# A decoder layer on one core: one scaled copy behind each exponential, and expert probabilities fetched by a small transfer

## The diff under test

The copies of u behind the four exponentials of a state go from none, two, one, one to one, one, one, one. Tanh of an expert tile stands in slot 10 instead of 11. The probability of a tile's expert is no longer picked by a product on GpSimd and a sum on VectorE: the sync engine, which knows the tile's expert, fetches the column of 128 values from the sorted rows in DRAM into one of three columns of `p_half`. The table `owner` of which expert has which tile is dropped, and with it an operation of VectorE and one of GpSimd in each group's sort; GpSimd does a product of one column in its place.

```diff
-        owner = sb("owner", [P, TILES + 1, E])
+        turn_on = sb("turn_on", [P, 1])
-        p_own = sb("p_own", [P, E])
-        p_half = sb("p_half", [P, 1])
+        p_half = sb("p_half", [P, TPR])
...
+            def load_p(tile, q, e):
+                rows = xs_dram.rearrange("(t p) d -> t p d", p=P)[tile]
+                sp.dma_start(p_half[:, q:q + 1], rows[:, bass.ds(e + (D - 1), 1)],
+                             allow_slow_non_contiguous=True).then_inc(p_in[q], 16)
...
                         load_gu((q + 1) % TPR, e)
+                        load_p(tile + 1, (q + 1) % TPR, e)
...
                     load_rows(tile + TPR, q)
+                    load_p(tile + TPR, q, e)
...
-                if s == 11:
-                    act.wait_ge(ph_done, t + 1)
-                    tanh(u, 7, p_half[:, 0:1])
+                if s == 10:
+                    act.wait_ge(p_in[q], 16 * (g * ROUNDS + r + 1))
+                    tanh(u, 7, p_half[:, q:q + 1])
...
-                    for b in ((), (0, 1), (2,), (3,))[c]:
+                    for b in ((0,), (1,), (2,), (3,))[c]:
                         scale_u(i, n + 1, (j + 1) % 2, b)
...
-                if s == 5:
-                    dve.wait_ge(p_picked, t + 1)
-                    v.tensor_reduce(p_half[:, :], p_own[:, :], AX.X, ALU.add).then_inc(ph_done, 1)
                 if s == 9:
-                    dve.wait_ge(ph_done, t + 1)
-                    glu(u, 7, p_half[:, 0:1])
+                    dve.wait_ge(p_in[q], 16 * (g * ROUNDS + r + 1))
+                    glu(u, 7, p_half[:, q:q + 1])
...
-                v.tensor_tensor(owner[:, :, :], tiles, first_tile[:, :].unsqueeze(1).to_broadcast([P, TILES + 1, E]), ALU.is_ge)
...
-                g_.tensor_tensor(owner[:, :, :], owner[:, :, :], past, ALU.subtract).then_inc(owner_done, 1)
+                g_.tensor_tensor(turn_on[:, :], ones[:, 0:1], ones[:, 0:1], ALU.mult)
...
-            def pick_p(g, r, q):
-                pool.wait_ge(xg_in[q], 16 * (g * ROUNDS + r + 1))
-                pool.wait_ge(h_done, g * UNITS + GB + r * TPR + q)
-                pool.wait_ge(owner_done, g + 1)
-                g_.tensor_tensor(p_own[:, :], xg[:, q, D:],
-                                 owner[:, bass.ds(r * TPR + q, 1), :].rearrange("p a e -> p (a e)"),
-                                 ALU.mult).then_inc(p_picked, 1)
```

More of the change, by code:

```diff
@@ L229, in decoder_layer_kernel @@
         xT_done = sem("xT_done")
-        p_picked = sem("p_picked")
-        owner_done = sem("owner_done")
-        ph_done = sem("ph_done")
+        p_in = [sem(f"p_in{q}") for q in range(TPR)]
         m_done = sem("m_done")
@@ L345, in head @@
                         load_gu(0, e)
+                        load_p(0, 0, e)
             def round_(i, r, ffn, last):
@@ L435, in _ @@
             last_down(1, e)
+            load_p(1, 1, e)
             sp.wait_ge(gu_ready, u0)
@@ L439, in _ @@
             load_gu(2, e)
+            load_p(2, 2, e)
             sp.wait_ge(d_ready, u0 + 1)
@@ L1036, in last_step @@
                 u = G * UNITS + GB + r * TPR + q
-                act.wait_ge(ph_done, t + 1)
-                tanh(u, 1 + q, p_half[:, 0:1])
+                act.wait_ge(p_in[q], 16 * (G * ROUNDS + r + 1))
+                tanh(u, 1 + q, p_half[:, q:q + 1])
                 copy_h(u, 4)
@@ L1368, in last_step @@
                 u = G * UNITS + GB + r * TPR + q
[L1369 to L1372, removed]
+                dve.wait_ge(p_in[q], 16 * (G * ROUNDS + r + 1))
+                glu(u, 1 + q, p_half[:, q:q + 1])
                 dve.wait_ge(last_ys_out[q], 16 * (r + 1))
@@ L1437, in group @@
                         for c in range(DC):
-                            if ffn and j % 4 == 1 and c == 0:
-                                pick_p(i - 1, r, j // 4)
                             times_c(i, HN + r * RN + j, j, c, 1 + r * TPR + j // 4)
@@ L1472, in _ @@
             group(GROUPS - 1, True, more=False)
-            with pool.Fori(0, ROUNDS) as r:
-                for q in range(TPR):
-                    pick_p(GROUPS - 1, r, q)
             for q in range(TPR):
```

## What the kernel has to compute

```python
delta = softplus(delta @ dt_proj_w.T + dt_proj_b)
A = -jnp.exp(A_log)
def step(h, inp):                       # along the tokens
    dt, b, xt, c = inp
    dA = jnp.exp(dt[:, :, None] * A)
    h = dA * h + dt[:, :, None] * b[:, None, :] * xt[:, :, None]
    y = jnp.einsum('bdn,bn->bd', h, c)
...
top_val, top_idx = jax.lax.top_k(x @ router_w, 2)
probs = zeros.at[rows, top_idx].set(jax.nn.sigmoid(top_val))
xin = probs.T[:, :, None] * x[None]
gate, up = jnp.split(jnp.einsum('etd,edf->etf', xin, gate_up_w), 2, axis=-1)
h = jax.nn.silu(gate) * up
expert_out = jnp.einsum('eti,eid->etd', h, down_w)
```

## The kernel as it stood

| | before |
|---|---|
| median of 3 runs | 4204.9 us |
| the profiled execution's own time | 4192.68 us |
| its span | 4191.0 us |
| granted TensorE clock, mean | 0.962 |
| PE busy | 3820.1 us, 91% |
| VectorE busy | 3298.0 us, 79% |
| ScalarE busy | 3114.5 us, 74% |
| GpSimd busy | 2877.5 us, 69% |
| 1640 to 1680 us: PE, VectorE, ScalarE, GpSimd busy of 40 us | 38.81, 38.98, 39.32, 38.40 |

### Its profile

How to read it: one execution, slowest core, us unless ns; L and a number is a source line. 1 busy time by engine, 2 the same in 40 slices (tenths; PEclk the granted TensorE clock), 3 DMA queues, 4 the chain that set the end, 5 groups by cost and what they waited for, 6 DMA issues and landing times. The chain is left out here.

```text
span 4191.0 us, 89377 instructions
## 1 busy us (share of the span) xinstructions
PE 3820.1 (91%) x24432; PEld 2875.0 (69%) x24432; DVE 3298.0 (79%) x4298; ACT 3114.5 (74%) x5465; POOL 2877.5 (69%) x2357
## 2 busy tenths in 40 slices
PE   6888899989999899998999989998999989999875
PEld 4665677766777667776677666776677766777642
DVE  6996589974999659995799758997599975999522
ACT  6995489944999359983699647995599945999311
POOL 4996189952999339992599717996289943999201
PEclk9999899999999899999999999999899999999888
DMA  4112034430444214442244413444144421444145
GB/s 140 54 53 66 15 130 151 153 115 34 143 150 155 79 56 151 150 138 67 88 152 151 135 47 111 152 150 126 40 130 151 153 97 53 149 150 138 61 172 180
DMA packets 181985, 480.57 MB, mean 115 GB/s; under 512 B 23056, under 2 KB 25872, under 8 KB 165264
## 3 DMA queue, kind: packets, MB, share of 16 engines
q1 hardware_dynamic: 169360, 435.86, 31.8%
q0 software_dynamic: 12416, 42.21, 3.0%
HBM read 407.67 MB, written 61.93 MB: 112 GB/s over the span
## 5 line engine op out<-in xcount | busy, mean ns | idle before, releaser
L1427 POOL TENSOR_TENSOR hC<-hs,c_bc 128x512 f32<-128x512 f32 x2048 | 2548.0, 1312 | 172.7 <-DVE hs L1221 163.6
L1221 DVE TENSOR_TENSOR_SCAN hs<-dA,ps 128x512 f32<-128x512 f32 x2048 | 2356.2, 1202 | 81.0 <-PE ps L581 66.6
L866 ACT ACTIVATE dA<-dtT,a_neg 128x508 f32<-128x508 f32 x2048 | 1419.1, 710 | 29.2 <-issue 15.2
L906 ACT ACTIVATE v_tok<-x1T,b_tok 128x512 f32<-128x512 f32 x2048 | 1406.3, 712 | 38.5 <-PE ps L581 37.2
L581 PE MATMUL ps<-ident,v_tok 128*128 128x128 f32 x8192 | 1246.7, 275 | 83.9 <-DVE hs L1221 66.0
L581 PEld LDWEIGHTS ps<-ident,v_tok 128*128 128x128 f32 x8192 | 969.3, 141 | 499.7 <-issue 264.4
L570 PE MATMUL ps<-ident,hC 128*128 128x128 f32 x8192 | 1246.9, 275 | 46.8 <-POOL hC L1427 13.3
L570 PEld LDWEIGHTS ps<-ident,hC 128*128 128x128 f32 x8192 | 945.6, 140 | 118.0 <-POOL hC L1427 112.7
L490 PE MATMUL ps<-w_gu,x2T 128*128 128x512 f32 x1216 | 618.8, 608 | 0.8 <-DVE acc L1113 0.8
L1443 POOL TENSOR_TENSOR v_tok<-alibi,negm 128x2048 f32<-128x2048 f32 x32 | 144.5, 4514 | 397.8 <-DVE hs L1274 330.8
L507 PE MATMUL ps<-w_down,hT 128*128 128x512 f32 x548 | 279.9, 600 | 8.0 <-ACT hT L840 8.0
(11 more groups left out here) (167 smaller groups left out, 3122.6 us busy)
## 6 DMA issues: line engine op xcount, KB each, us to landing
c_bc<-c_dram SPq DMA_DIRECT2D x512, 256.0 KB, 3.4
w_gu<-in_gu SPq DMA_DIRECT2D x128, 1024.0 KB, 7.0
w_down<-in_down SPq DMA_DIRECT2D x118, 512.0 KB, 3.9
xg<-xs_dram SPq DMA_DIRECT2D x120, 260.0 KB, 3.7
ys_dram<-pbc SPq DMA_DIRECT2D x110, 256.0 KB, 3.4
x_raw<-in_x SPq DMA_DIRECT2D x8, 1024.0 KB, 6.1
dA<-in_ctx SPq DMA_DIRECT2D x8, 1024.0 KB, 5.3
uT<-k_one SPq DMA_DIRECT2D x128, 64.0 KB, 2.0
```

The costliest lines, as they stand in the source:

```text
L866: act_fn(dA[:, c, :, 1:P], dtT[:, c, :].rearrange("p (b t) -> p b t", b=GB)[:, :, 1:P], ACT.Exp, scale=a_neg[:, c, bass.ds(n, 1)]).then_in ...
L906: act_fn(v_tok[:, slot, b, :], u_tok[:, b, :], ACT.Copy, scale=b_tok[:, b, bass.ds(n, 1)]).then_inc(v_act, 1)
L1221: v.tensor_tensor_scan(hs[:, c, :], dA[:, c, :, :].rearrange("p b t -> p (b t)"), bank(4 + (DC * j + c) % 3), 0.0, ALU.mult, ALU.add).then ...
L1427: g_.tensor_tensor(hC[:, c, :], hs[:, c, :], c_bc[:, j % AHEAD, :], ALU.mult).then_inc(hc_done, 1)
```

## On the chip

The kernel now needs 0.82% more time.

| | before | after |
|---|---|---|
| median | 4201.22 us (4186.72 to 4205.03, 4 runs) | 4235.14 us (4232.58 to 4237.5, 4 runs) |
| ratio, 95% interval | | 1.0082 [1.0066, 1.0098] |
| span of the profiled execution | 4191.0 us | 4230.9 us |
| one expert tile in a scan loop | 20.84 us | 21.37 us |
| last mask operation of VectorE (the scan loops lie before it) | 3880.58 us | 3927.94 us |

What follows compares the result with a forecast made beforehand. The prediction took rings of waits between nearly full engines to bound the expert tiles. From 4204.9 us it took 4 us for the tiles and 3 us for last stage and sort: about 4197 us, 8 times in 10 within 4168 to 4224.

Steps and rivals of the forecast that it cites:

- No engine bounds the loop; rings of waits do: Scan loops with expert tiles: four engines over 95% busy, rings of waits set the tile's 20.79 us, 105 tiles.
- The first copy of u waits about 1.1 us at its new place: Behind the first exponential, the copy waits about 1.1 us for TensorE's fourth turn of the state before; second exponential queues.
- The ring closes through the last copy of u three states on and the turn of slot 4: Expert tile: 13.47 us between copies, plus 0.61, 0.71 and 5.93 us, about 20.75 us; leaves 4 us gain in 105 tiles.
- the ring that was summed: The forecast's ring from the first copy of u through a later copy to the next first copy, about 20.75 us.
- Tanh one slot earlier takes 0.27 us of waiting out of each tile: VectorE's gated product no longer waits 0.27 us behind tanh; 28 us in 105 tiles were that the only ring.
- The small transfers cost nothing: Issued early in their tile, nothing waits for them; last stage and sort together gain 2 to 4 us.
- The strongest way to slower: Expert tiles: ring through the first copy longer than summed, say 20.95 us, kernel 4222 us; slower in general 0.26.

## Review

### Why the prediction was wrong

The change made the kernel 0.82% slower, 4235.1 against 4201.2 us, where 4197 us within 4168 to 4224 was forecast. The main cause, shown by leaving one thing out and by moving one thing: behind each exponential of a state now stands one scaled copy of u, so the first copy, which waits for TensorE's turn behind the gate-up matmuls, holds up one exponential more. That lengthens by one ScalarE operation, 0.61 us, a ring (a closed chain of waits from one tile to the next) that already stood about 0.1 us short of setting the pace of an expert tile: first copy of u in slot 8, copy of hT (the turned hidden values) in slot 14, down projection, TensorE's unbroken work up to slot 7 of the next tile, first copy again. A tile went from 20.84 to 21.37 us, and 105 tiles make 55 us. The change without the new order of copies took 4180.5 us, ratio 0.9956, and the whole change with only the copy of hT one slot earlier took 4169.5 us, ratio 0.9922.

The new order alone took 4267.0 us, ratio 1.0151, a tile 21.44 us. It lengthened another ring by the same operation: first copy of u, tanh in slot 11, the gated product on VectorE, its scans, down projection, and TensorE back to the first copy. That ring set the pace before, and it goes from 20.86 to 21.48 us in the tiles read; TensorE waits for hT no more often there than before (34 times, 20.1 us). In the whole change tanh stands a slot earlier, this ring is no longer the longest, and the one through hT takes its place.

Step by step:

- *No engine bounds the loop; rings of waits do.* Right. The four engines were over 95% busy before, none of them had more instructions after, and the tile still grew by 0.53 us. The tile was taken as 20.79 us from a single pair of tanh; the mean of a group's 15 tiles is 20.82 us.
- *The first copy of u waits about 1.1 us at its new place, and the second exponential queues behind it.* Right in mechanism: 0.97 us, against 0.29 us before.
- *The ring closes through the last copy of u three states on and the turn of slot 4, about 20.75 us.* This is the step that failed: not the longest ring was summed. The ring through hT stood already at 20.7 to 20.8 us in the kernel before, and nearly all of it could be read from that kernel's trace: in the rows below the copy of hT starts at 1645.46 and the next at 1666.25; from the first copy of u at 1658.54 that is 7.71 us, and from the down projection at 1646.08 to that first copy 12.46 us. From hT to the matmul it takes 0.51 us where the matmul waits for it, as the kernel after shows, and 0.62 to 0.69 us before, where it does not wait. That makes 20.68 us, and 20.79 to 20.86 us with the slack. The moved exponential adds 0.61 us, which gives 21.3 us; measured 21.37. With the whole change in and only the copy of hT moved one slot earlier, the tile fell to 20.52 us and the kernel to 4169.5 us, ratio 0.9922.

```profile
1645.46 0.36 ACT L840 ACTIVATE hT<-ps 128x256 f32<-128x256 f32 x1
...
1646.08 1.02 PE L507 MATMUL ps<-w_down,hT 128*128 128x512 f32 x2
```

```profile
1666.25 0.36 ACT L840 ACTIVATE hT<-ps 128x256 f32<-128x256 f32 x1
...
1666.94 1.02 PE L507 MATMUL ps<-w_down,hT 128*128 128x512 f32 x2
```

- *Even the ring that was summed is shorter.* It was put at 20.75 us with the whole fourth copy (0.71 us) in it. The turn's first three matmuls need only the copies before it, so only 0.47 us lie between the start of the fourth copy and the turn in the kernel with hT a slot earlier, and the ring comes to at most 14.08 + 0.47 + 5.97 = 20.52 us, the tile of that kernel. It would have let the kernel become faster; the ring through hT did not.
- *Tanh one slot earlier takes 0.27 us of waiting out of each tile.* The wait did go, but with the old order of copies the tile gained only 0.09 us (20.84 to 20.75), and the time 8 us: the ring through tanh was the longest before, but there the ring through hT, 7.71 + 0.51 + 12.54 = 20.76 us, takes over. With the new order it gained 0.07 us (21.44 to 21.37).
- *The small transfers cost nothing, and they and the shorter sort save 2 to 4 us outside the loops.* The sign was right, the size too small: alone they gave a ratio of 0.9977 [0.9962, 0.9991], 4 to 16 us, with the tile unchanged. In the last stage ScalarE's wait of 29.6 us for the sum is gone. From the first to the last tanh of that stage, one profiled execution each, it took 101.2 us before, 99.4 with the transfers alone and 96.1 in the whole change. Which part of the saving comes from there and which from the sort is not shown.
- *The strongest way to slower: the ring through the first copy longer than summed, 20.95 us a tile, 4222 us.* The first copy was the place and the sign was right, but the ring was another, and it cost 0.4 us a tile more than that.

The parts do not add up exactly: 55 us from the tiles less 12 us from the transfers make 43 us, where 28 to 41 us were measured. The rest of the profiled spans (span less 105 tiles) differs by up to 28 us between the six kernels, with mean granted clocks of 0.957 to 0.964, and its cause stays open.

### What to carry to other kernels

Where every engine is nearly full, list all rings that pass through an operation that is to be moved, not the first that closes: follow each consumer of the delayed engine (here tanh, hT and the last copy) over to the other engine and back, and sum each. A wait that does not show before, such as the down projection's for hT, can be about 0.1 us from binding. Several rings can share the operation that is moved, and each grows with it: here the one through tanh and the one through hT both grew by 0.61 us, and taking tanh out of the way only handed the pace to the other. Spreading work evenly over slots can put an operation that must wait in front of one that need not; alone, that cost 0.60 us a tile here, and a consumer that lies on the way (hT, 1.22 us earlier) may be the cheaper thing to move.

### What the runs showed of the hardware

On ScalarE two of these operations of 0.71 us each start 0.61 us apart, as these two after the change do, so the price of moving one is 0.61 us:

```profile
1646.24 0.70 ACT L875 ACTIVATE dA<-dtT,a_neg 128x508 f32<-128x508 f32 x1
...
1646.85 0.71 ACT L915 ACTIVATE v_tok<-x1T,b_tok 128x512 f32<-128x512 f32 x1
```

The Trainium skill, "ScalarE: Activation LUTs", section "What ACT_TABLE_LOAD costs", states that back-to-back ACTIVATEs overlap by about 93 ns, and the 0.09 to 0.10 us here agrees.

A transfer of 128 values of 4 bytes each took 6.5 us at the median from issue to landing, more than the 3.9 us of the 260 KB of rows. In the timeline it is issued 0.58 us after the 1024 KB of gate-up weights, which took 6.9 us; that it waits for them is a guess that no run tests. It lands about 12 us before the tanh that uses it (issue at 1650.94, tanh at 1670.05), and no ScalarE or VectorE instruction of the scan loops waits for it. The 17279 packets more (199264 against 181985) went with a rise of that queue's share from 31.8% to 32.4%, and with the transfers alone the tile did not change.
